# A three-layer interaction network without its hardware loop, with one load per step

## What was changed

The four parts are these. The hardware loop of 8 trips becomes a straight program of 32 steps, with constants in place of register values in waits and addresses. The step past the end, the first `layer2` on an empty group, and the stand-ins for tiles before the first (memsets and counts of semaphores started ahead) are gone, and a few explicit waits take their place. The field rows of a step, before six loads from three host tensors, are laid out on the host as `x_all` and come as one load over 128 partitions. At the head, the weights of layer 0 and the biases are issued from ScalarE's queue, the first step comes as three loads, the second step's rows are issued between chunks 2 and 3 of the weights of layer 1, and the weights of layer 2 after the rows of the third step.

```diff
-            for dst, src in ((w0_a, w0a), (w0_b, w0b)):
-                sp.dma_start(dst[:, :, :].rearrange("p g m -> p (g m)"), src).then_inc(s_w0_in, 16)
-            load_plain(0, 0, s_first[0])
-            load_shifted(0, 0, 0, FIRST_TILES, s_first[0])
-            load_shifted(0, 0, FIRST_TILES, FULL, s_first[1])
-            load_last(0, 0, s_first[1])
...
-            load_xn(0, 0)
+            def load_x(g, start, stop, done):
+                sp.dma_start(xa[g % 2][:, start:stop, :], x_all[g, :, start:stop, :]).then_inc(done, 16)
...
+            for q in range(3):
+                load_x(0, FIRST_SLOTS[q], FIRST_SLOTS[q + 1], s_first[q])
+            load_xn(0)
             w1_v = w1.rearrange("k (j h) -> k j h", h=HID)
             for q in range(CHUNKS):
                 sp.dma_start(w1_f[:, fields_of(q), :], w1_v[:, fields_of(q), :]).then_inc(s_w1[q], 16)
-            load_x(1, 1)
-            sp.dma_start(w2_s[:, :, :].rearrange("p j h -> p (j h)"), w2).then_inc(s_w2, 16)
+                if q == 2:
+                    load_x(1, 0, XSLOTS, s_x[1])
             sp.wait_ge(s_clear, 4)
-            place_diag(0, 0)
-            with sp.Fori(0, TRIPS) as i:
-                for a in range(PER_TRIP):
-                    g, par = PER_TRIP * i + a + 1, (a + 1) % 2
+            place_diag(0)
+            for g in range(NSTEPS):
+                if g + 2 < NSTEPS:
                     sp.wait_ge(s_out0, g + 1)
-                    load_x(g + 1, 1 - par)
-                    sp.wait_ge(s_dve, TILES * ND * (g - 1) + ND)
-                    sp.wait_ge(s_act, TILES * NA * (g - 1) + NA)
-                    load_xn(g, par)
-                    place_diag(g, par)
+                    load_x(g + 2, 0, XSLOTS, s_x[g % 2])
+                if g == 0:
+                    sp.dma_start(w2_s[:, :, :].rearrange("p j h -> p (j h)"), w2).then_inc(s_w2, 16)
+                if g + 1 < NSTEPS:
+                    if g > 0:
+                        sp.wait_ge(s_dve, TILES * ND * g)
+                        sp.wait_ge(s_act, TILES * NA * g)
+                    load_xn(g + 1)
+                    if g > 0:
+                        sp.wait_ge(s_pair, TILES * g)
+                    place_diag(g + 1)
...
-            with pe.Fori(0, TRIPS) as i:
-                for a in range(PER_TRIP):
...
+            for tile in range(NTILES):
+                g, t = tile // TILES, tile % TILES
+                if t == 0:
+                    pe.wait_ge(s_x1l, g + 1)
+                for c in range(CHUNKS):
+                    r = t * CHUNKS + c
+                    if r in SUM_AT and g + 1 < NSTEPS:
+                        sum_products(g + 1, SUM_AT.index(r))
+                    if c == PAIR_AT and tile >= 2:
+                        pair_sums(tile - 2)
+                    n = tile % GROUP_TILES * CHUNKS + c - R_FROM
+                    if tile >= GROUP_TILES and 0 <= n < R_CHUNKS:
+                        layer2(tile // GROUP_TILES - 1,
+                               slice(n * FIELDS // R_CHUNKS, (n + 1) * FIELDS // R_CHUNKS))
+                    if tile == 0:
+                        pe.wait_ge(s_w1l, c + 1)
+                    layer1(tile, c)
...
+            for dst, src in ((w0_a, w0a), (w0_b, w0b)):
+                act.dma_start(dst[:, :, :].rearrange("p g m -> p (g m)"), src).then_inc(s_w0_in, 16)
...
```

More of the change, by code:

```diff
@@ L15 @@
 NSTEPS = COLS // STEP
[L16 to L19, removed]
+NTILES = NSTEPS * TILES
+GROUP_TILES = 16
+NGROUPS = NTILES // GROUP_TILES
+GROUP_B = GROUP_TILES * TILE_B
 COPIES = P // FIELDS
@@ L58 @@
 BANKS = 4
-FORM_AT = [4 * g for g in range(GROUPS)]
+FORM_AT = [4 * g for g in range(ZT)]
 ROUND_AT = [r + 1 for r in FORM_AT]
@@ L89, in act_through, with cin_kernel @@
 def act_through(tile, c):
-    return NA * (tile + 1) + ACT_CHUNKS.index(c) + 1
+    return NA * tile + ACT_CHUNKS.index(c) + 1
 def dve_through(tile, c):
-    return ND * (tile + 1) + sum(fields_of(k).stop - fields_of(k).start for k in DVE_CHUNKS if k <= c)
-def cin_kernel(nc, x_twice, x_rep, x_last, x_row, w0a, w0b, w1, w2, b0, b1, b2, out):
+    return ND * tile + sum(fields_of(k).stop - fields_of(k).start for k in DVE_CHUNKS if k <= c)
+def cin_kernel(nc, x_all, x_row, w0a, w0b, w1, w2, b0, b1, b2, out):
     with ExitStack() as ctx:
@@ L129, in cin_kernel @@
         b2_16 = sb("b2_16", [P, 1])
[L132 to L134 removed]
+        xa = [sb(f"xa{p}", [P, XSLOTS, STEP]) for p in range(2)]
         xn = [sb(f"xn{p}", [P, TILES, JX]) for p in range(2)]
@@ L164, in cin_kernel @@
         s_w2 = sem("s_w2")
-        s_first = [sem(f"s_first{q}") for q in range(2)]
+        s_first = [sem(f"s_first{q}") for q in range(3)]
         s_x = [sem(f"s_x{p}") for p in range(2)]
@@ L211, in cin_kernel, with filled, bank_of, load_xn @@
         CHAIN = NA + 1
[L212 to L218, removed]
+        DIAG_LOADS = 16 * 2 * TILE_B
+        FIRST_SLOTS = (0, 2, 5, XSLOTS)
+        LANDED = {1: 1, 2: 1, 3: 1, 4: 2, 5: 2, 6: 2}
+        def filled(tile, c):
+            return (tile * CHUNKS + c) // BANKS + 1
+        def bank_of(tile, c):
+            return (tile * CHUNKS + c) % BANKS
         @block.sync
         def _(sp):
[L223 to L249, removed]
+            def load_x(g, start, stop, done):
+                sp.dma_start(xa[g % 2][:, start:stop, :], x_all[g, :, start:stop, :]).then_inc(done, 16)
+            def load_xn(g):
+                sp.dma_start(xn[g % 2][:, :, :], x_row[g * P:g * P + P, :, :]).then_inc(s_xn[g % 2], 16)
+            def place_diag(g):
+                par = g % 2
                 sp.wait_ge(s_xnl, g + 1)
@@ L304, in split_matmul, with sum_products @@
                 return pe.matmul(out_, w_l, m_h, start=False, stop=stop)
[L307 to L311, removed]
+            def sum_products(g, t):
+                par = (g + t) % 2
+                pe.wait_ge(s_zl, ZT * g + t + 1)
+                if t == 0 and g > 0:
+                    pe.wait_ge(s_out0, g)
                 if t < FULL:
@@ L385, in _, with round_z @@
+            pair_sums(NTILES - 2)
+            pair_sums(NTILES - 1)
+            layer2(NGROUPS - 1, slice(0, FIELDS))
         @block.scalar
         def _(act):
-            def round_z(g, odd, t, z=z[:, :]):
-                par = (odd + t) % 2
-                act.wait_ge(s_z, GROUPS * g + t + 1)
-                if not isinstance(g, int) or t > 1:
-                    act.wait_ge(s_sum0, GROUPS * g + t - 1)
+            def round_z(g, t, z=z[:, :]):
+                par = (g + t) % 2
+                act.wait_ge(s_z, ZT * g + t + 1)
+                if g > 0 or t > 1:
+                    act.wait_ge(s_sum0, ZT * g + t - 1)
@@ L423, in round_xn, with round_x2 @@
-            def round_xn(g, par, loads):
-                act.wait_ge(s_xn[par], loads)
-                act.activation(xn_h[par][:, :, :], xn[par][:, :, :], ACT.Copy).then_inc(s_xnh, 1)
-            def save_pair(tile, u):
-                act.wait_ge(s_pair, tile + 3)
+            def round_x2(tile):
+                act.wait_ge(s_x2, tile + 1)
+                if tile >= 2:
+                    act.wait_ge(s_pair, tile - 1)
+                act.activation(x2_h[tile % 2][:, :], x2[tile % 2][:, :], ACT.Copy).then_inc(s_x2h, 1)
@@ L430, in save_pair, with round_xn @@
+            def round_xn(g):
+                act.wait_ge(s_xn[g % 2], 16 * (g // 2 + 1))
+                act.activation(xn_h[g % 2][:, :, :], xn[g % 2][:, :, :], ACT.Copy).then_inc(s_xnh, 1)
+            def save_pair(tile):
+                u = tile % GROUP_TILES
+                act.wait_ge(s_pair, tile + 1)
+                if u == 0 and tile > 0:
+                    act.wait_ge(s_out1, tile // GROUP_TILES)
                 act.activation(pair[:, :, TILE_B * u:TILE_B * u + TILE_B],
@@ L447, in _ @@
                         act.activation(w0_l[rows, FULL, :], w0_a[rows, FULL, :], ACT.Copy).then_inc(s_w0h, 1)
-                if t >= FIRST_TILES:
-                    round_w1(t - FIRST_TILES)
+                if t >= 2:
+                    round_w1(t - 2)
             act.wait_ge(s_consts, 3 * 16)
-            round_x1(0, 0)
-            round_xn(0, 0, 16)
-            for q in range(GROUPS - FIRST_TILES, CHUNKS):
+            round_x1(0)
+            round_xn(0)
+            for q in range(ZT - 2, CHUNKS):
@@ L483, in _ @@
-            round_x2(TRIPS * TRIP_TILES - 1, 1)
-            save_pair(TRIPS * TRIP_TILES - 2, TRIP_TILES - 2)
-            save_pair(TRIPS * TRIP_TILES - 1, TRIP_TILES - 1)
+            for tile in range(NTILES):
+                g, t = tile // TILES, tile % TILES
+                if t == 0:
+                    act.wait_ge(s_xn[g % 2], 16 * (g // 2 + 1))
+                for c in ACT_CHUNKS:
+                    r = t * CHUNKS + c
+                    if g + 1 < NSTEPS:
+                        for k in range(ZT):
+                            if r == own_chunk(ACT_CHUNKS, ROUND_AT[k]):
+                                round_z(g + 1, k)
```

(125 more changed lines are left out.)

267 lines of the change are left out of this document (94 added, 173 removed).

## The computation

```python
def _cin_layer(X0, Xi, W, b):
    Wr = W.reshape(H, F0_, Fi)
    return jnp.einsum('hjk,bjd,bkd->bhd', Wr, X0, Xi) + b[None, :, None]
Xi = X0                                   # (1024, 39, 16) f32
for W, b in [(W0, b0), (W1, b1), (W2, b2)]:   # 128 outputs each
    Xi = _cin_layer(X0, Xi, W, b)
    res.append(Xi.sum(axis=2))
return jnp.concatenate(res, axis=1)       # (1024, 384)
```

## The kernel as it stood

| what | value |
|---|---|
| time, median of 3 runs (lowest to highest) | 1270.87 us (1268.06 to 1270.99) |
| time of the profiled execution: its span | 1270.8 us |
| TensorE matmul busy | 1191.4 us, 94%, 5559 matmuls |
| VectorE busy | 1064.0 us, 84% |
| GpSimd busy | 1046.7 us, 82% |
| ScalarE busy | 936.2 us, 74% |
| DMA queue of the loads | 92.42 MB, 33.7% of 16 engines' span |
| chain that ended last | TensorE 73%, issue 11%, GpSimd 7%, VectorE 3% |

### Profiler output for the unedited kernel

The page is one execution under the profiler, slowest core; times in us unless marked ns, Lnnn a source line. Parts: engine busy times, 40 slices in busy tenths (PEclk is TensorE's granted clock), DMA queues, the critical chain, the costliest instruction groups (busy, mean ns, idle before and its releaser), DMA issues.

```text
span 1270.8 us, 27995 instructions
## 1 busy us (share of the span) xinstructions
PE 1191.4 (94%) x5559; PEld 982.8 (77%) x5559; DVE 1064.0 (84%) x3018; ACT 936.2 (74%) x3132; POOL 1046.7 (82%) x1047
## 2 busy tenths in 40 slices
PE   2699998999899998999989999899989999899996
PEld 1588887888788886888868888788878888688885
DVE  4579996899879997799967999689977999779992
ACT  3568885788758886688866888578875888668882
POOL 3569996799859997799977999679985999779994
PEclk9799998999999999999989999899999999999998
DMA  9823333333313333033331333333331333303331
GB/s 223 180 45 71 70 76 76 74 71 70 71 36 77 79 79 81 6 78 78 78 79 31 69 70 75 76 70 74 70 67 40 77 79 79 81 7 78 78 78 54
DMA packets 89789, 93.81 MB, mean 74 GB/s; under 512 B 45826, under 2 KB 50306, under 8 KB 89498
## 3 DMA queue, kind: packets, MB, share of 16 engines
q1 hardware_dynamic: 89626, 92.42, 33.7%
HBM read 85.39 MB, written 1.57 MB: 68 GB/s over the span
## 4 chain that ended last, share of the span: by engine, by line
PE 73%; issue 11%; POOL 7%; DVE 3%; ACT 2%; SPq 2%; DMA 2%; POOLq 0%; DVEq 0%; ACTq 0%
PE y L302 18%; PE y L304 18%; PE y L303 18%; PE r_ps L348 6%; POOL acc_a L625 6%; PE x_ps L302 3%; PE x_ps L304 3%; PE x_ps L303 3%; DVE acc_d L544 2%; DMA xl<-x_last 2%; PE pair_ps L302 2%; ACT prod L415 1%; PE pair_ps L303 1%; PE pair_ps L304 1%; SPq L269 1%
## 5 line engine op out<-in xcount | busy, mean ns | idle before, releaser
L625 POOL TENSOR_TENSOR acc_a<-acc_a,prod 128x512 f32<-128x512 f32 x512 | 686.4, 1341 | 155.6 <-ACT prod L415 120.3
L544 DVE SCALAR_TENSOR_TENSOR acc_d<-y,xn,acc_d 128x128 f32<-128x128 f32 x2176 | 615.2, 340 | 59.1 <-PE y L304 33.9
L415 ACT ACTIVATE prod<-y,xn 128x128 f32<-128x128 f32 x2048 | 580.1, 382 | 104.8 <-PE y L304 100.6
L302 PE MATMUL y<-w_h,x_h 128*128 128x512 f32 (+1 forms) x1280 | 512.1, 400 | 44.5 <-DVE acc_d L544 41.1
L304 PE MATMUL y<-w_h,x_l 128*128 128x512 f32 (+1 forms) x1280 | 502.3, 392 | 0.0
L303 PE MATMUL y<-w_l,x_h 128*128 128x512 f32 (+1 forms) x1280 | 501.9, 392 | 0.0
L302 PEld LDWEIGHTS y<-w_h,x_h 128*128 128x128 f32 x1280 | 244.6, 191 | 105.5 <-DVE acc_d L544 48.9
L304 PEld LDWEIGHTS y<-w_h,x_l 128*128 128x128 f32 x1280 | 243.8, 190 | 52.0
L303 PEld LDWEIGHTS y<-w_l,x_h 128*128 128x128 f32 x1280 | 245.1, 191 | 45.3
L394 ACT ACTIVATE z_h<-z 128x512 fp32r<-128x512 f32 (+1 forms) x228 | 136.9, 600 | 144.7 <-DVE z L492 132.1
L492 DVE TENSOR_TENSOR z<-xs,xr 128x512 f32<-128x512 f32 x195 | 192.8, 988 | 60.3 <-issue 36.9
(11 more groups left out here) (51 smaller groups left out, 713.7 us busy)
## 6 DMA issues: line engine op xcount, KB each, us to landing
xs<-x_twice SPq DMA_DIRECT2D x99, 468.0 KB
xl<-x_last SPq DMA_DIRECT2D x34, 408.0 KB
xr<-x_rep SPq DMA_DIRECT2D x34, 256.0 KB
xs<-x_twice SPq DMA_DIRECT2D x33, 132.0 KB
diag_h<-xn_h SPq DMA_DIRECT2D x264, 10.0 KB, 1.8
diag_l<-xn_l SPq DMA_DIRECT2D x264, 10.0 KB, 1.8
xn<-x_row SPq DMA_DIRECT2D x33, 80.0 KB, 12.2
w_s<-w SPq DMA_DIRECT2D x1, 2496.0 KB, 26.0
```

The lines of the kernel that those rows point to most:

```text
L302: pe.matmul(out_, w_h, m_h, start=start, stop=False)
L415: last = act.activation(dst[:, s, :], y[bank][:, s, :], ACT.Copy, scale=xn[a % 2][:, t, CJ * c + s:CJ * c + s + 1])
L544: step = dve.scalar_tensor_tensor(out=acc, in0=y[bank][:, s, :], scalar=x, in1=acc if f else b1_row[:, :], op0=ALU.mult, op1=ALU.add)
L625: return pool.tensor_tensor(out_, in0, in1, ALU.add)
```

## Expected

The prediction took TensorE to bound the kernel inside a trip. From 1270.9 us it subtracted 54 (loop), 8.7, 5 and 3 (head) and 4 (step past the end), giving 1196 us, 8 times in 10 between 1180 and 1210 us.

## Measured

Run time went down by 3.0%.

The change took the kernel from 1269.63 us to 1231.37 us (medians of four runs each), a ratio of 0.970 with a 95% interval of 0.968 to 0.972. It is faster, by about half of the 75 us that were forecast.

A forecast was written before the change was run, and what follows sets the result against it.

The forecast's parts named there:

- the head: Start and first step: 8.7 us from the empty group, 5 us of VectorE's row wait and 3 us for a quicker first step.
- the end: Last step: dropping the step past the end saves some 4 us of matmuls; the 24.5 us after the last reduction stay.
- Inside a trip TensorE bounds the kernel: Steps within a loop trip: TensorE sets the pace, with plain steps of 33.6 us each.
- The pause at the jump: Start of each new trip: the loop costs 7.7 us; seven times that, some 54 us, goes in a straight program.
- its first matmul: After the pause at a new trip: TensorE's next matmul takes 0.80 us, counted in the loop's 7.7 us.
- the empty group: First step in the loop: last-layer work on an empty group, 8.7 us, goes whole.
- the wait for the second step's rows: Head: VectorE waited 12.77 us; only 5 us credited, since small rows queue behind two loads of over 2 MB.
- a quicker first step: Head: 3 us credited as saved.
- The strongest way to the other side: Straight program: instruction fetch causes the pause, met as often or more, plus late weights: about 1285 us; slower given 0.02.

## Review

### Why the prediction was right in its parts and wrong in its sum

The forecast was 1196 us, between 1180 and 1210 us; 1231.4 us were measured. It took 54 us off for the jump of the loop, 16.7 us for the head and 4 us for the end, and left the steps in between as they were. A trip of the loop held four steps. Of the 32 steps, "fourth steps" are here the seven that also do the last layer for 16 tiles (and, before, held the jump); the others, but for the first and the last, are "plain".

**The step that failed: "Inside a trip TensorE bounds the kernel", carried over to the straight program.** The forecast took the plain step of 33.6 us as TensorE's and therefore as unchanged by the change, and had no term for GpSimd. But TensorE's own pace is 33.3 us, and GpSimd needed 34.0 us for the four tiles of a step in the loop: it fell behind by a little in each (steps of 33.3, 33.6 and 34.0 us) and caught up once per trip, where the other engines did the last layer and stood at the jump. In the straight program its four tiles took 35.4 us. So GpSimd became the bound: 64% of the chain that ended last, before 7%. The 23 plain steps cost 25.0 us more than before, and the seven fourth steps took 43.7 us each where 42.3 us were forecast, 10 us more; together 35 us, which is nearly the whole miss (the head gained 3.8 us more than forecast, the end 1.7 us less). It was the longer tiles and not the lost pause: with GpSimd's program alone put back into a loop, and the pause at the jump still gone, the plain steps were 33.3, 33.6 and 34.0 us again, and GpSimd caught up in the last layer's work alone (it waited there 5.4 and 2.1 us for ScalarE).

**The main cause: GpSimd's straight program needs 35.4 us for a step where TensorE needs 33.3 us.** Two experiments show it. With GpSimd's program alone put back into a loop, its four tiles took 34.0 us again, and the kernel 1202.6 us (a single run, beside 1270.0 us of the kernel before), 6.6 us above the forecast: 29 of the 35 us come back by the form of GpSimd's program alone, with the loads and the other engines' programs as after the change. And GpSimd is the bound because VectorE's forming of the products `z`, which reads two operands in SBUF, and GpSimd's adds hold each other up: with one of the two operands taken from PSUM (which leaves the products out), all else as after the change, every plain step took 33.3 us, TensorE was busy throughout, and the kernel took 1185.3 us (ratio to before 0.934).

GpSimd's 1.34 us a step fall into two parts. About 0.8 us is idle time between its adds: the straight program has an instruction of its own for the wait on the add before, and three adds in each tile then start 0.07 us later (8.02 against 7.82 us per tile where no `z` is formed). The rest, some 0.6 us, is in longer operations at the meetings with VectorE. With VectorE's program alone looped this second part went and the first stayed: four tiles of 34.7 us. That the placing of the wait makes the first part is read from the rows; it was not changed by itself. Why the moments of the meetings fall out worse when both programs are straight is not settled: forming `z` 0.6 us later in the same kernel moved GpSimd's tiles by only 0.4 us a step and the time not at all (1231.9 us).

The Trainium skill states the contention ("SBUF — State Buffer", section "Who interferes with whom"): a VectorE instruction with two SBUF inputs contends with a GpSimd instruction that reads SBUF, and "Issue order, not op shape, decides who blocks." The traces agree: where both began at 142.31 us, VectorE's forming kept its 0.69 us and GpSimd's add went from 0.74 to 1.27 us; and where GpSimd was first, VectorE's forming went to 1.16 us.

**The pause at the jump: right in kind.** The forecast put 7.7 us per trip on the loop, 54 us in all, with VectorE's idle time as its sign. The measured gain in the seven fourth steps was 44.2 us, because GpSimd's pace took 10 us back; with GpSimd's program looped, and so its tiles shorter, it was 51 us. With one load per step and the loop kept, a fourth step took 48.0 us in place of 50.0 us, so about 2 us of the 7.7 us were the loads'. The other part goes with the jump of VectorE: with VectorE alone looped, steps with a jump took 51.2 to 52.4 us and steps without 43.3 to 44.0 us, and it idled for 6.02 us at one. A part of the price was paid after the pause, and the forecast named only its first matmul. In the kernel before, TensorE had stood for 3.56 us at the first trip's end, and its granted clock was then 0.50 for 5.3 us, the lower of its two levels (1.2 GHz):

```profile
198.10:203.40 5.30, 5.27 (x12) 4.14 (x13) 2.99 (x9) 3.81 (x14) 0.00 (x0) 0.50 0.81 147
```

The first number pair is the stretch and its length, the second TensorE's busy time and matmuls, and 0.50 the clock. Twelve matmuls began there 0.43 us apart, and 0.23 us apart right behind at a granted clock of 1.00: an estimated 2.4 us at this jump. The Trainium skill ("Runtime: NRT & Kernel Launch", section "Instruction fetch mechanics") says that a taken branch whose target is outside the current two-page window has to wait for the fetch of its page, and that this is one reason why kernels prefer to be unrolled fully where possible. VectorE's idle time at each jump agrees with the first half; no run here shows the window. For the second half this case shows both signs: unrolling VectorE gains, unrolling GpSimd loses.

**The head: right in kind, a little small in sum, and it is the load's shape that pays.** 8.7 us for the empty group, 5 us of the wait for the second step's rows and 3 us for a quicker first step make 16.7 us; measured were 20.5 us (6.7 to the first reduction, 13.8 in the first step). The second step's small rows did queue behind the larger loads, as forecast: ScalarE waited 7.52 us for them. What the forecast did not see is how far the head hangs on the one load over 128 partitions. With the six loads put back into the straight program, the first reduction came at 43.3 us instead of 26.4 us and the kernel took 1259.1 us, only 0.8% below before, since a chunk of layer 1's weights came 12.21 us late behind them; with the one load alone in the old loop, in the old order, it took 1238.2 us. So 32 of the 38 us are to be had by the load alone, and the straight program with the new order and six loads brings 11 us.

**The end: small, and right in kind.** The last step and what follows gained 2.3 us against 4 us forecast. **The strongest way to the other side** was a pause of fetching that a straight program would meet as often or more; it did not appear: VectorE has no wait in the straight program that the rows leave without a reason.

### What to carry to other kernels

Before a step's time is carried over to a changed program, set each engine's own time per step beside it, since the next engine may have no room left: here GpSimd already needed 34.0 us where TensorE needed 33.3 us, and the new form of its program took it to 35.4 us. Try unrolling engine by engine, since here the same edit gained on VectorE and lost on GpSimd. An operation on VectorE with two SBUF operands is also work of GpSimd's wherever GpSimd has no slack, so such operations belong in the sum of both engines.

### What the runs showed of the hardware that was not expected

- The straight form is not always the quicker one. GpSimd's chain of adds needs 8.02 us a tile where the wait on the add before stands on a semaphore instruction of its own, and 7.82 us where that wait is on the add itself and the other one on a register instruction ahead of it.
- A jump of VectorE's loop costs 5 to 6 us of idle time here (5.08 us in the kernel before, 6.02 us with VectorE alone in a loop). GpSimd's jumps went both ways with the same work in the loop: its first add came some 8 us late after a jump in the kernel before (8.36 us at the second), and at once with GpSimd alone in a loop, where a fourth step takes 42.7 us against 42.0 us where TensorE alone sets the pace.
- Six loads of a step over parts of the partitions and one over all 128 move about the same bytes (86.7 and 90.1 MB on the queue in the straight program), but the queue's packets hold the 16 engines for 31.8% and 21.0% of the span; with the order of the head as after the change, the one load brought the first reduction 17 us earlier.
